# First-layer context attention: 32-row score tiles, exponentials turned in ten flat blocks, block-diagonal values, and an earlier weight split

**Trace summary.** How to read it: one execution, slowest core, us unless ns; L and a number is a source line. 1 busy time by engine, 2 the same in 40 slices (tenths; PEclk the granted TensorE clock), 3 DMA queues, 4 the chain that set the end, 5 groups by cost and what they waited for, 6 DMA issues and landing times.

```text
span 1246.1 us, 18545 instructions
## 1 busy us (share of the span) xinstructions
PE 1139.7 (91%) x7050; PEld 956.8 (77%) x7050; DVE 767.0 (62%) x1794; ACT 601.9 (48%) x1096; POOL 159.1 (13%) x117
## 2 busy tenths in 40 slices
PE   7749999989999856799999999999999999999896
PEld 4537888978888744688888988889888889889632
DVE  5774556475565677657666567665867656664247
ACT  4213232433333444556565556564656565664353
POOL 6130000120733614200000000000000000000001
PEclk9878878789999976799999999999999999999998
DMA  6000000000000100000000000000000000000001
GB/s 211 0 1 1 1 1 1 1 1 1 1 1 1 34 0 1 1 2 1 1 2 1 1 2 1 1 2 1 1 1 1 2 1 1 2 1 1 1 0 34
DMA packets 10550, 9.97 MB, mean 8 GB/s; under 512 B 3627, under 2 KB 9695, under 8 KB 9951
## 3 DMA queue, kind: packets, MB, share of 16 engines
q1 hardware_dynamic: 10463, 8.79, 2.2%
HBM read 7.60 MB, written 1.05 MB: 7 GB/s over the span
## 4 chain that ended last, share of the span: by engine, by line
PE 71%; ACT 14%; DVE 9%; issue 5%; POOL 0%; DMA 0%; POOLq 0%; DVEq 0%; ACTq 0%
PE PS L1368 66%; ACT KA L814 8%; ACT BIG L831 4%; PE PS L1380 4%; DVE X_ODD L882 1%; PE PS L1730 1%; DVE st L871 1%; DVE REG L904 1%; DVE X_EVEN L882 1%; DVE mv L874 0%; DVE mxm L1253 0%; ACT BIG L639 0%; DVE Y L918 0%; DVE Y L882 0%; DVE VXA L1220 0%
## 5 line engine op out<-in xcount | busy, mean ns | idle before, releaser
L1368 PEld LDWEIGHTS PS<-VXA,BIG 128*128 128x128 f32 (+1 forms) x3136 | 397.0, 192 | 47.6 <-ACT BIG L831 23.7
L1368 PE MATMUL PS<-VXA,BIG 128*128 128x65 f32 (+2 forms) x3136 | 399.3, 272 | 9.2 <-ACT BIG L831 9.2
L831 ACT ACTIVATE BIG<-PS 128x512 f32<-128x512 f32 (+1 forms) x320 | 187.0, 594 | 178.7 <-PE PS L1368 175.8
L1253 DVE TENSOR_REDUCE mxm<-PS 128x1 f32<-128x512 f32 x256 | 170.7, 688 | 98.3 <-PE PS L1368 94.0
L814 ACT ACTIVATE KA<-PS,b1s 64x512 fp32r<-64x512 f32 (+1 forms) x256 | 128.5, 502 | 51.5 <-PE PS L1368 45.8
L1368 PE MATMUL PS<-QA,KA 128*128 128x512 f32 (+1 forms) x320 | 145.7, 455 | 0.0
L510 POOL TENSOR_TENSOR rs<-ve,half_neg 128x4 f32<-128x4 f32 (+1 forms) x29 | 30.3, 1047 | 888.2 <-DVE ve L876 888.2
L1368 PE MATMUL PS<-QB,KB 128*128 128x512 f32 (+1 forms) x320 | 126.2, 394 | 0.0
L1368 PE MATMUL PS<-KA,QA 128*128 128x512 f32 (+1 forms) x512 | 116.2, 331 | 2.8 <-DVE mxm L1253 2.6
L1368 PEld LDWEIGHTS PS<-KA,QA 128*128 128x128 f32 x512 | 87.0, 190 | 23.0 <-DVE mxm L1253 4.8
L736 ACT ACTIVATE BIG<-PS 128x512 f32<-128x512 f32 x72 | 42.3, 596 | 96.6 <-PE PS L1368 96.3
(11 more groups left out here) (250 smaller groups left out, 1683.8 us busy)
## 6 DMA issues: line engine op xcount, KB each, us to landing
X_EVEN<-in_x SPq DMA_DIRECT2D x4, 256.0 KB, 3.8
VXA<-in_L_ffn_Wg SPq DMA_DIRECT2D x1, 1024.0 KB, 5.7
VXA<-in_L_ffn_Wu SPq DMA_DIRECT2D x1, 1024.0 KB, 7.8
VXA<-in_L_ffn_Wd SPq DMA_DIRECT2D x1, 1024.0 KB, 9.4
REG<-in_L_xattn_Wkv SPq DMA_DIRECT2D x1, 1024.0 KB, 4.9
QB<-crow SPq DMA_DIRECT2D x64, 2.0 KB
out<-X_EVEN SPq DMA_DIRECT2D x4, 256.0 KB, 2.3
wq1s<-in_L_xattn_Wq SPq DMA_DIRECT2D x1, 512.0 KB, 8.6
```

The source lines that it names most:

```text
L831: act.activation(PX[0:rows, g % 4, :], PS[0:rows, g % 2, :], ACT.Exp, scale=SCALE_W).then_inc(pw_ready, 1)
L1253: dve.tensor_reduce(mxm[:, p % 2, h, m:m + 1], PS[:, 2 + g % 2, :], AX.X, ALU.max).then_inc(mu_free, 1)
L1368: return pe.matmul(dst, lhsT, rhs, start=start, stop=stop, **kw)
```

**Timings so far.**

| what | value |
|---|---|
| time, median of 3 runs | 1247.82 us (1247.13 to 1249.44) |
| span of the profiled execution | 1246.1 us |
| PE / DVE / ACT / POOL busy over the span | 91% / 62% / 48% / 13% |
| chain that ended last: PE / ACT / DVE / issue | 71% / 14% / 9% / 5% |
| 60 to 90 us: PE busy, granted clock | 13.03 of 30 us, 0.72 |
| 150 to 180 us: PE busy, granted clock | 30.00 of 30 us, 0.72 |
| 239 to 262 us: PE busy, granted clock | 17.91 of 23 us, 0.87 |
| 270 to 300 us: PE busy, granted clock | 29.31 of 30 us, 1.00 |

**Computes.**

```python
x = _layernorm(x + _L0_attn_ref(x))
x = _layernorm(x + _L0_xattn_ref(x, ctx_1024, ctx_1024, ...))
x = _layernorm(x + _L0_ffn_ref(x, ...))          # router, 8 experts + shared
x = _layernorm(x + _L1_attn_ref(x, ...))
x = _layernorm(x + _L1_xattn_ref(ctx_1024, x, ...))
x = _layernorm(x + _L1_ffn_ref(x, ...))

def _L0_xattn_ref(query, key_, value, Wq, bq, Wk, bk, Wv, bv, Wo, bo):
    Q = _split_heads(query @ Wq + bq)            # 16 heads of 8
    K = _split_heads(key_ @ Wk + bk)             # 77 keys
    V = _split_heads(value @ Wv + bv)
    scores = jnp.einsum('bhqd,bhkd->bhqk', Q, K) * scale
    attn = jax.nn.softmax(scores, axis=-1)
    out = jnp.einsum('bhqk,bhkd->bhqd', attn, V)
    return concat_heads(out) @ Wo + bo
```

**Modification.** Scores: the keys are kept in a block of four heads for each of four groups of 32 rows (KBD is now 4 x 77 columns a batch), and each tile's scores are four matmuls over 32 rows each, into four banks. VectorE builds KBD for all batches; GpSimd no longer does. VectorE takes all maxima in one operation and subtracts in one. Turning: the 1,232 exponentials of a row are taken as a flat row and turned in ten blocks of 128 columns (the last has 80), three lane A banks a tile, all copied out by ScalarE. Mixing: ten matmuls, each with a block of values (VBD) that holds the columns of the two or three heads that the block touches and zeros elsewhere, accumulated in one bank of lane V. VBD is cleared by GpSimd at the start and filled by small DMAs. The context work (keys, values) comes ahead of the first batch's attention output. ScalarE rounds one expert's weights in each of the tiles 3 to 11, and GpSimd takes the remainders between its other work there.

```diff
+        KBD = nc.alloc_sbuf_tensor_at("KBD", [P, B, HPG, CK], F32, offset=qa_at)
+        VBD = nc.alloc_sbuf_tensor_at("VBD", [P, CHUNKS, B, 3 * (DH + 1)], F32, offset=qa_at + 4 * B * HPG * CK)
...
+            sp.wait_ge(v_free, LV["v0",] + 1)
+            for h, c, k0, r0, n in value_pieces():
+                at = (DH + 1) * (h - chunk_heads(c)[0])
+                sp.dma_start(VBD[r0:r0 + n, c, :, at:at + DH + 1], v0x[k0:k0 + n, :, h, :]).then_inc(vbd_in, 16)
...
+            pool.memset(VBD[:], 0.0).then_inc(consts, 1)
...
-            for b in range(1, B):
-                pool.tensor_tensor(KBD[:, b], k0T[:, b, :].unsqueeze(1).broadcast_to([P, NH, CK]),
-                                   hmask[:].unsqueeze(2).broadcast_to([P, NH, CK]), ALU.mult).then_inc(kbd_more, 1)
...
             rstd(("B", 0))
+            for e in range(4):
+                split_w(e)
             residual0(B - 1)
             split_x(0)
             rstd(("B", 1))
+            for e in range(4, EXPERTS):
+                split_w(e)
             split_x(1)
             rstd(("B", 2))
-            for e in range(EXPERTS):
-                split_w(e)
-                if e == 2:
-                    rstd(("B", 3))
+            rstd(("B", 3))
...
-                evac(("pT", tt, 0), PT0[:, tt % 2, 0:4, :].rearrange("p h n -> p (h n)"), rows=CK)
-                evac(("pT", tt, 2), PT0[:, tt % 2, 8:12, :].rearrange("p h n -> p (h n)"), rows=CK)
+                for g in range(2):
+                    evac(("pT", tt, g), PT0[:, tt % 2, 4 * g:4 * g + 4, :].rearrange("p c n -> p (c n)"))
+                n = LA["pT", tt, 2]
+                act.wait_ge(a_full, n + 1)
+                act.activation(PT0[:, tt % 2, 8, :], bank_a(n)[:, 0:P], ACT.Copy)
+                act.activation(PT0[0:chunk_rows(9), tt % 2, 9, :], bank_a(n)[0:chunk_rows(9), P:2 * P], ACT.Copy).then_inc(a_free, 1)
+                if 3 <= tt < 3 + EXPERTS:
+                    split_w(tt - 3)
...
-                dve.tensor_scalar_add(k0T[:].rearrange("p b k -> p (b k)"), bank_v(n)[:, 0:B * CK], b0s[:, 1:2]).then_inc(v_free, 1)
-                dve.wait_ge(v_free, n + 1)
-                dve.tensor_tensor(KBD[:, 0], k0T[:, 0, :].unsqueeze(1).broadcast_to([P, NH, CK]),
-                                  hmask[:].unsqueeze(2).broadcast_to([P, NH, CK]), ALU.mult).then_inc(kbd_ready, 1)
+                for b in range(B):
+                    ins = dve.scalar_tensor_tensor(KBD[:, b], bank_v(n)[:, CK * b:CK * b + CK].unsqueeze(1).broadcast_to([P, HPG, CK]), b0s[:, 1:2],
+                                                   hm4[:].unsqueeze(2).broadcast_to([P, HPG, CK]), ALU.add, ALU.mult)
+                ins.then_inc(v_free, 1)
...
-                for g in (1, 3):
-                    n = LV["pT", tt, g]
-                    dve.wait_ge(v_full, n + 1)
-                    dve.tensor_copy(PT0[:, tt % 2, 4 * g:4 * g + 4, :].rearrange("p h n -> p (h n)"), bank_v(n)[0:CK, :]).then_inc(v_free, 1)
...
-                for n, (h0, hn) in enumerate(((0, 6), (6, 6), (12, 4))):
-                    ins = mm(PS[:, n, 0:hn * CK], QT0[:, b, P * t:P * t + P], KBD[:, b, h0:h0 + hn, :].rearrange("p h k -> p (h k)"))
+                for g in range(HG):
+                    rows = slice(P // HG * g, P // HG * (g + 1))
+                    ins = mm(PS[:, g, 0:HPG * CK], QT0[rows, b, P * t:P * t + P], KBD[rows, b].rearrange("p h k -> p (h k)"))
                 ins.then_inc(s0_ready, 1)
...
-                for g in range(4):
-                    lane = lane_a if g % 2 == 0 else lane_v
-                    lane(("pT", tt, g), transposes([sm[:, 4 * g + i, :] for i in range(4)]))
+                for g in range(3):
+                    lane_a(("pT", tt, g), transposes([SM[:, tt % 2, P * c:P * c + chunk_rows(c)] for c in range(4 * g, min(4 * g + 4, CHUNKS))]))
...
-                for h in range(NH):
-                    ins = mm(PS[:, 3, (DH + 1) * h:(DH + 1) * (h + 1)], PT0[:, tt % 2, h, :], v0x[:, b, h, :])
-                ins.then_inc(pv0_full, 1)
+                def emit(bank):
+                    for c in range(CHUNKS):
+                        rows, (first, n) = chunk_rows(c), chunk_heads(c)
+                        ins = mm(bank[:, (DH + 1) * first:(DH + 1) * (first + n)], PT0[0:rows, tt % 2, c, :], VBD[0:rows, c, b, 0:(DH + 1) * n],
+                                 start=c == 0, stop=c == CHUNKS - 1, skip_group_check=True)
+                    return ins
+                lane_v(("pv0", tt), emit)
```

More of the change, by code:

```diff
@@ L40 @@
 CYCLES = 3
+CHUNKS = (NH * CK + P - 1) // P
+HG = 4
+HPG = NH // HG
 LN_EPS = 1e-5
@@ L54, with chunk_rows, chunk_heads, value_pieces @@
 LN = {key: n for n, key in enumerate(LN_KEYS)}
+def chunk_rows(c):
+    return min(P, NH * CK - P * c)
+def chunk_heads(c):
+    first = P * c // CK
+    return first, (P * c + chunk_rows(c) - 1) // CK - first + 1
+def value_pieces():
+    pieces = []
+    for h in range(NH):
+        at = CK * h
+        while at < CK * (h + 1):
+            c = at // P
+            end = min(CK * (h + 1), P * (c + 1))
+            pieces += [(h, c, at - CK * h, at - P * c, end - at)]
+            at = end
+    return pieces
 def between0(tt):
@@ L100, in lane_a_tasks @@
 def lane_a_tasks():
-    t = [("xT", "A", b) for b in range(B)] + [("rb", b) for b in range(B)]
-    t += [("ctxT",), ("xT", "B", 0), ("qT0", 0)]
+    t = [("xT", "A", b) for b in range(B)] + [("rb", 0), ("ctxT",)] + [("rb", b) for b in range(1, B)]
+    t += [("xT", "B", 0), ("qT0", 0)]
     for tt in range(TILES):
-        t += [("pT", tt, 0), ("pT", tt, 2)]
+        t += [("pT", tt, g) for g in range(3)]
         for kind, b in between0(tt):
@@ L126, in lane_v_tasks @@
 def lane_v_tasks():
-    t = [("oA", 0), ("oA", 1), ("k0",), ("v0",), ("cb0",), ("oA", 2), ("oA", 3)]
+    t = [("k0",), ("v0",), ("cb0",)] + [("oA", b) for b in range(B)]
     for tt in range(TILES):
-        t += [("pT", tt, 1), ("pT", tt, 3)]
+        if tt:
+            t += [("pv0", tt - 1)]
         for kind, b in between0(tt):
             t += {"y": [("yB", b)], "route": [("router", b)]}.get(kind, [])
-    t += [("yB", B - 1), ("router", B - 2)]
+    t += [("pv0", TILES - 1), ("yB", B - 1), ("router", B - 2)]
     for e_all in range(B * EXPERTS):
@@ L244, in decoder @@
         hmask_s = sb("hmask_s", [P, NH])
+        hm4 = sb("hm4", [P, HPG])
         iota = sb("iota", [P, E])
@@ L287, in decoder @@
         cbias = sb("cbias", [P, 2])
+        qa_at = (nc.sbuf_base + 31) // 32 * 32
         QA = [[sb(f"QA{r}{h}", [P, S], F32R) for h in range(2)] for r in range(3)]
@@ L326, in decoder @@
         SM = BIG[:, 0:2 * NH * CK].rearrange("p (r n) -> p r n", r=2)
-        PT0 = BIG[0:CK, 2560:2560 + 2 * NH * P].rearrange("p (r h n) -> p r h n", r=2, h=NH)
+        PT0 = BIG[:, 2560:2560 + 2 * CHUNKS * P].rearrange("p (r c n) -> p r c n", r=2, c=CHUNKS)
         QT0 = vflat[:, 3 * NW:3 * NW + 2048].rearrange("p (b n) -> p b n", b=B)
-        ctxT, k0T = (vflat[:, 3 * NW + n:3 * NW + n + B * CK].rearrange("p (b k) -> p b k", b=B) for n in (2048, 2048 + B * CK))
+        ctxT = vflat[:, 3 * NW + 2048:3 * NW + 2048 + B * CK].rearrange("p (b k) -> p b k", b=B)
         ctxn = vflat[0:CK, 3 * NW + 2048 + 2 * B * CK:3 * NW + 2048 + 2 * B * CK + B * D].rearrange("p (b d) -> p b d", b=B)
-        KBD = REG[:, 0:B * NH * CK].rearrange("p (b h k) -> p b h k", b=B, h=NH)
+        KBD = nc.alloc_sbuf_tensor_at("KBD", [P, B, HPG, CK], F32, offset=qa_at)
+        VBD = nc.alloc_sbuf_tensor_at("VBD", [P, CHUNKS, B, 3 * (DH + 1)], F32, offset=qa_at + 4 * B * HPG * CK)
         bv1b = BIG[:, 5120:5120 + NHP * P].rearrange("p (c n) -> p c n", c=NHP)
@@ L380, in decoder @@
         uphi_ready, uplo_ready, xhi_ready, xlo_ready = (sem(n) for n in ("uphi_ready", "uplo_ready", "xhi_ready", "xlo_ready"))
-        kbd_ready, kbd_more, bv1_ready, setup_done = (sem(n) for n in ("kbd_ready", "kbd_more", "bv1_ready", "setup_done"))
-        s0_ready, s0_sub, p0_ready, pv0_full, pv0_free = (sem(n) for n in ("s0_ready", "s0_sub", "p0_ready", "pv0_full", "pv0_free"))
+        vbd_in, bv1_ready, setup_done = (sem(n) for n in ("vbd_in", "bv1_ready", "setup_done"))
+        s0_ready, s0_sub, p0_ready = (sem(n) for n in ("s0_ready", "s0_sub", "p0_ready"))
         dl_ready, etop_ready = sem("dl_ready"), sem("etop_ready")
@@ L400, in decoder @@
                 + [(wkv1s[:, 512 * n:512 * n + 512], WKVHI[:, 512 * n:512 * n + 512], WKVLO[:, 512 * n:512 * n + 512]) for n in range(4)])
-        N_CONST = 19
+        N_CONST = 20
+        N_VBD = 16 * len(value_pieces())
         N_POOL = 22
@@ L475, in _ @@
             pool.memset(v0x[:], 1.0).then_inc(consts, 1)
+            pool.memset(VBD[:], 0.0).then_inc(consts, 1)
             pool.iota(topi[:, 0, 0, :], pattern=[[1, E]], base=0, channel_multiplier=0).then_inc(consts, 1)
-            pool.wait_ge(consts, 12)
+            pool.wait_ge(consts, 13)
```

(71 more changed lines are left out.)

**Estimate beforehand.** The prediction took TensorE to bound the sixteen query tiles. Savings of 12 + 24 + 20 + 7 + 5 less 13 us added made 55 us, so 1193 us, range 1170 to 1216.

**Outcome.** The edit saved 4.6% of the run time.

| what | before | after |
|---|---|---|
| time, median | 1247.63 us (4 runs, 1247.13 to 1249.44) | 1190.89 us (4 runs, 1190.02 to 1195.22) |
| ratio | | 0.9543, 95% interval 0.952 to 0.9565 |
| span of the profiled execution | 1246.1 us | 1188.3 us |

The span fell by 57.8 us. Two events that both kernels have cut it in three: the scores of the second query tile (79.06 us before, 66.69 us after) and the first expert product (238.68 and 187.50 us). The part ahead of the tiles gave 12.4 us, the tiles 38.8 us (159.6 to 120.8), and what follows 6.6 us.

A forecast was written before the change was run, and what follows sets the result against it.

The forecast's parts named there:

- The forecast's way to a slower kernel: In each tile, turning, evacuation, exponential and weight split fall in series, ScalarE pacing at over 10 us: 1253 us; slower 0.02.
- Turning and mixing: In the query tiles, 10 turned blocks instead of 16 save 12 us, and 320 mixing passes instead of 512 save 24.
- a third turn that waits: In each tile, the third turn needs a bank ScalarE must first empty: about 0.6 us a tile, 10 us added.
- The overlap of the scores: In the tiles, four 32-row matmuls overlap; about half of 40 us stays hidden by VectorE's maximum and subtraction, giving 20 us.
- The forecast's price for no overlap: In the tiles, if the 32-row score matmuls do not overlap, 20 us less is saved, so 1213 us.
- Ahead of the tiles: Before the tiles, four VectorE writes (9.66 us) beside GpSimd's key spread become four short, earlier VectorE operations: 7 us saved.
- added setup: In the first stage, setup and context work add 3 us.
- Behind the tiles: After the tiles, GpSimd's weight split keeps TensorE waiting between expert products; done earlier it gives about 5 us.

**Why the prediction was right in its total and wrong in its terms.**

The forecast was 1193 us in 1170 to 1216, by 55 us of savings; the kernel took 1190.89 us, 57 us less. That the total came out is partly luck, as its terms miss by 10 to 20 us each way and cancel. The main cause of the gain is the turning and mixing in ten blocks instead of sixteen: with the old turning and mixing and full-row scores the kernel took 1239.78 us, with the new ones and full-row scores 1195.48 us, 44 of the 57 us. The rest by the timed runs is about 8 us between the kernel before and the one that has all the old tile work, and 0 to 5 us from the 32-row scores, which no pair of runs separates from nothing.

**What bounds the stage.** The forecast said TensorE, and that held: with the whole change it was busy 114.8 of the 120.8 us of the tiles. The forecast's way to a slower kernel, a chain in which ScalarE paces each tile, did not form: ScalarE was busy 58.1 of the 120.8 us, and TensorE waited 3.8 us for it.

**Turning and mixing: forecast 36 us less 10 us for a third turn that waits, so 26; measured 44.** The mechanism was right and its size was not. Scaling the busy time of the rows by the number of passes holds only while the clock stays. At full speed the work fell by an estimated 23 us, from 160.9 us at a clock of 0.81 (130) to 119.4 us at 0.90 (107), and about 18 us came with the clock; by the pass times at the full clock, 5.55 and 3.79 us a tile, the work is 28 us and the clock's share 13. The deduction of 10 us for ScalarE emptying a bank was too large: TensorE waited 1.7 us for it in the changed kernel, 6 times at most 0.3 us, and with full-row scores 4.5 us, 15 times 0.3 us. ScalarE begins to empty the first bank while TensorE still turns the next four blocks.

**The overlap of the scores: forecast 20 us, half of it hidden behind VectorE; in the tiles it brought nothing.** This is the step that failed. The matmuls overlap as hoped, 0.80 us a tile at the full clock against 2.28 over all rows. But VectorE hid nothing: with 32-row scores TensorE waited 2.2 us for its subtraction inside the loop. The forecast's price for no overlap, 1213 us, fails by the same step: with full-row scores and all else as changed the kernel took 1195.48 us. The clock took the saving. One profile of each form, and the clock over the whole program in four runs of each, show:

| scores, with the new turning and mixing | length of the tiles | granted clock | length x clock | time | clock of the whole program, 4 runs |
|---|---|---|---|---|---|
| 128 rows | 119.4 us | 0.90 | 107 us | 1195.48 us | 0.953 to 0.958 |
| 64 rows | 116.1 us | 0.81 | 94 us | 1190.55 us | 0.945 to 0.947 |
| 32 rows (the change) | 120.8 us | 0.68 | 82 us | 1190.89 us | 0.930 to 0.936 |

Length times clock falls by 25 us and the length does not: whatever the overlap saves in full-speed time comes back as a lower clock. That the clock of the tiles follows the score form is shown by these runs, and by three others with 32-row scores, which lie at 0.68, 0.68 and 0.72. What in the chip makes it so isn't shown. What may be left of the 0 to 5 us is the earlier start of the tiles, 66.69 against 72.93 us: the keys of 32-row scores are spread over four heads instead of 16 (with the 64-row scores' eight heads the tiles start at 69.18 us).

The Trainium skill's page "TensorE: Matmul & The Clock Gate", section "HAM oscillation — how this bites in real kernels", ties falls of the clock to stretches in which TensorE waits. Here that is not enough to explain them: from 96 to 106 us TensorE was busy all 10.00 us with 32-row scores and the clock was 0.67, while with full-row scores it was busy 9.38 us and the clock 1.00. The measurement decides.

**Ahead of the tiles: forecast 7 us less 3 us of added setup; the trace shows 12.4 us.** Four short VectorE writes that ran beside GpSimd's spreading of the keys shrank from 9.66 to 3.03 us, as forecast. The added 3 us never showed. It was overlooked that the context work at its old place, just ahead of the third batch's attention output, stopped TensorE: it waited 4.6 and 1.3 us there for VectorE to empty banks. With the context work put back there, the tiles started 5.1 us later.

The Trainium skill's page "SBUF — State Buffer", section "SBUF: two separate sides", describes a port pair shared by VectorE and GpSimd: where a VectorE operation needs both ports, whichever engine starts first holds the pair for its whole instruction. The trace agrees that VectorE stands still, but for longer than one instruction: one of its writes took 8.89 us, where others take 0.34, while GpSimd ran five operations in a row from 65.44 to 74.33 us, the 6.67 us of the key spread among them.

**Behind the tiles: forecast 5 us.** TensorE is busy 22.88 of the first 23.3 us instead of 18.23, and from the first expert product to the end the kernel needs 6.6 us less; with the split put back TensorE is busy 18.74 us again. The path was another than forecast: TensorE did not wait for the blocks of the split but 4.5 us for VectorE, four of whose writes took 4.10 us beside GpSimd's split and 1.12 us without it. The timed runs with the split put back (1194.03 us, 1182.96 to 1198.15) are too spread to confirm the size.

Ahead and behind together the forecast had 9 us net and the profiles show 19. The 8 us between the kernel with all the old tile work (1239.78 us) and the kernel before (1247.85 us) don't confirm the 9: that kernel still spreads 16 heads on VectorE, and its tiles start at 72.85 us, 6.2 us later than the changed kernel's.

**What to carry to other kernels.**

In a stretch where the granted clock moves between its two levels, a saving can't be priced from busy time: compare length times clock, and test each part on its own, since one part can earn the clock that another spends. Fewer matmul passes that fill the array's height paid here, and with a higher clock on top; packing small matmuls beside each other cut their time to about a third and lost all of it to the clock. Before a move of side work is priced, read what TensorE, which works in order, waits for at the old place.

**What the runs showed of the hardware.**

- Row groups run beside each other: eight passes of 308 columns took 2.28 us over 128 rows, 1.31 us in two groups of 64 and 0.80 us in four groups of 32, all at the full clock. Over the tiles, 120 passes of 680 ns filled 17.9 us, 4.6 at a time; with full rows 120 passes of 504 ns filled 42.1 us, 1.4 at a time. The Trainium skill's page "TensorEngine Tiling (Array Packing)", section "Theoretical Speedup", says up to 2x and 4x; here it was 1.7x and 2.9x.
- The granted clock fell while TensorE worked without a pause. With 32-row scores the ten microseconds from 96 us ran at 0.67, a mix of 1.2 and 2.4 GHz (1.00 from 100 to 102 us, 0.50 from 104 to 106), with TensorE busy throughout (first fence, the kernel after); with full-row scores the same stretch ran at 2.4 GHz alone (second fence):

```profile
96.00:106.00 10.00, 10.00 (x66) 7.96 (x65) 6.81 (x8) 5.63 (x13) 0.00 (x0) 0.67 0.00 1
```

```profile
96.00:106.00 10.00, 9.38 (x65) 7.77 (x64) 5.36 (x6) 5.47 (x13) 0.00 (x0) 1.00 0.01 2
```

- With full-row scores in both, ten blocks to turn and mix instead of sixteen came with a clock of the tiles of 0.90 instead of 0.81. The blocks also grew, from 77 to 128 rows in the mixing; which of the two raised the clock no run separates.
- A VectorE write stood through five GpSimd operations in a row and took 8.89 us instead of 0.34.
